# Collecting the expert outputs inside the tile loop of a two-layer transformer with two expert stages

## The diff under test

The gathers of expert outputs move into the loop's time: token rows get 24 buffers in place of 8, and all token gathers are issued ahead of the output gathers, which go to buffers of their own and to freed token buffers. They are ordered by choice, the lowest slots first, and each choice waits only for as many stores as a table, worked out from the slots, says. The output array is first filled with zeros. All eight shared up blocks run before the one-hots' products; the gates move from GpSimd to VectorE, and all shared down-projections stand behind the loop. The one-hots are made for eight choices at a time, and ScalarE multiplies the token numbers in. The second half's router weights are worked out after the token numbers. Behind the loop, outputs are mixed for two token tiles in turn, and six of the eight tiles are normalised by ScalarE and added by GpSimd.

```diff
-SHARED_AT = {OUT1 + TB: (0, 1), ROUTE + 1: (2,)}
-SILU_AT = {NORM6: (0, 1), ROUTED_EXP: (2,)}
-LATE = 6
-LEFT = 4
+SHARED_AT = {OUT1: (0,), OUT1 + TB: (1, 2), ROUTE + 1: (3,)}
+AT_ONCE = 3
 NSB = SH * HS // P
+UP_BANK = (0, 2, 4, 0, 2, 0, 2, 0)
+UP_AFTER = {3: 0, 4: 1, 5: 3, 6: 4, 7: 5}
...
+RING = 24
...
+        XGR = [XG[:, r, :] for r in range(U)] + [vf[:, r * D:(r + 1) * D] for r in range(RING - U)]
+        wqf = wq_sb[:, :, :].rearrange("p k c -> p (k c)")
+        CG = [wqf[:, r * D:(r + 1) * D] for r in range(6)] + [wo_sb[:, r, :] for r in range(KT)] + \
+             [XGR[(NTILE - RING + r) % RING] for r in range(RING)]
...
+            sp.wait_ge(s_zero, 1)
+            sp.dma_start(y_dram.rearrange("(n p) d -> p n d", p=P),
+                         PR[:, 1, 0, 0:D].unsqueeze(1).broadcast_to([P, NTILE, D])).then_inc(s_zeroed, 16)
...
+            pool.memset(PR[:, 1, 0, 0:D], 0.0).then_inc(s_zero, 1)
...
             for b in range(B):
                 pool.wait_ge(s_hd[b], 16)
             pool.wait_ge(s_idx, 1)
             for i in range(NTILE):
-                if i >= U:
-                    pool.wait_ge(s_tx, i - U + 1)
-                pool.indirect_dma_start(out=XG[:, i % U, :], out_offset=None, in_=h_dram,
+                if i == U:
+                    pool.wait_ge(s_wk, 1)
+                if i >= RING:
+                    pool.wait_ge(s_tx, i - RING + 1)
+                pool.indirect_dma_start(out=XGR[i % RING], out_offset=None, in_=h_dram,
                                         in_offset=bass.IndirectOffsetOnAxis(ap=tok_of[:, i:i + 1], axis=0)
-                                        ).then_inc(s_gx[i % U], 16)
-            pool.wait_ge(s_tx, NTILE)
-            for r in range(4):
-                pool.wait_ge(s_st[r], 16 * NTILE // 4)
-            for n in range(NC):
-                if n >= U:
-                    pool.wait_ge(s_mx, n - U + 1)
-                pool.indirect_dma_start(out=XG[:, n % U, :], out_offset=None, in_=y_dram,
+                                        ).then_inc(s_gx[i % RING], 16)
+            pool.wait_ge(s_last, 1)
+            for j in range(NC):
+                k, c = TOPK1 - 1 - j // NT, j % NT
+                if c == 0:
+                    _, stored = nc.values_load_multi_w_load_instructions(
+                        TABS[k:k + 1, 0:1], engines=[mybir.EngineType.Pool], min_val=16, max_val=16 * NTILE // 4)
+                    for r in range(4):
+                        pool.wait_ge(s_st[r], stored[0])
+                    pool.tensor_tensor(unread[:, k:k + 1], unread[:, k:k + 1], unread[:, k:k + 1], ALU.add)
+                if j >= OWN:
+                    pool.wait_ge(s_tx, NTILE - RING + j - OWN + 1)
+                n = c * TOPK1 + k
+                pool.indirect_dma_start(out=CG[j], out_offset=None, in_=y_dram,
                                         in_offset=bass.IndirectOffsetOnAxis(ap=slotu[:, n:n + 1], axis=0)
-                                        ).then_inc(s_yg[n % U], 16)
+                                        ).then_inc(s_yg[c], 16)
+            for c in range(NT - 2):
+                pool.wait_ge(s_hn, c + 1)
+                pool.tensor_tensor(X[:, c, :], X[:, c, :], H[:, c, :], ALU.add).then_inc(s_tfin, 1)
...
+            def shared_up(u, parts=(0, 1)):
...
                 w = WSGU[:, u % NSB, :]
-                for part in range(2):
+                for part in parts:
                     for kt in range(KT):
                         w0 = (part * KT + kt) * P
-                        mm = pe.matmul(bank(2 * (u % 2) + part), w[:, w0:w0 + P], XT[:, u // NSB, kt, :],
+                        mm = pe.matmul(bank(UP_BANK[u] + part), w[:, w0:w0 + P], XT[:, u // NSB, kt, :],
                                        start=(kt == 0), stop=(kt == KT - 1))
-                mm.then_inc(s_gu, 1)
+                if parts[-1]:
+                    mm.then_inc(s_gu, 1)
...
+            def shared_down(c):
+                for n in range(NSB):
+                    mm = pe.matmul(bank(c // 2)[:, c % 2 * D:(c % 2 + 1) * D],
+                                   SACT[n][c // TB][:, c % TB * P:(c % TB + 1) * P], WSD[:, n, :],
+                                   start=(n == 0), stop=(n == NSB - 1))
+                mm.then_inc(s_sd, 1)
...
+            shared_up(4, (0,))
...
-            shared_up(3)
+            shared_up(4, (1,))
+            for u in (5, 6, 7):
+                shared_up(u)
...
-                if n == 9:
...
-                pe.wait_ge(s_lo1, n + 1)
+                if n % (2 * TOPK1) == 0:
+                    pe.wait_ge(s_lo1, n // (2 * TOPK1) + 1)
+                    pe.wait_ge(s_named, n // TOPK1 + 2)
                 mm = pe.matmul(bank(5)[:, 0:NTILE], LO1[n // (NC // 2)][:, n % (NC // 2), :], HI1[:, n, 0:NTILE],
                                start=(n == 0), stop=(n == NC - 1))
             mm.then_inc(s_tok, 1)
-            for u in range(LEFT, LATE):
-                shared_up(u)
...
+            pe.wait_ge(s_sg, 2 * NSB)
...
-            pe.wait_ge(s_ye, NTILE)
-            pe.wait_ge(s_gt, NSB)
-            for c in range(TB):
-                shared_down(c)
-            for u in range(LATE, 2 * NSB):
-                shared_up(u)
-            pe.wait_ge(s_gt2, 2 * NSB - LEFT)
-            for c in range(TB, NT):
+            pe.wait_ge(s_gt, 2 * NSB)
+            for c in range(NT):
                 shared_down(c)
...
-                did(sc.activation((RA, RB)[u % 2][:, :], bank(2 * (u % 2)), ACT.Silu))
-                did(sc.activation(SACT[u % NSB][u // NSB], bank(2 * (u % 2) + 1), ACT.Copy), s_sg)
+                if u < AT_ONCE:
+                    did(sc.activation(SACT[u % NSB][u // NSB], bank(UP_BANK[u]), ACT.Silu), s_sg)
+                else:
+                    did(sc.activation(SACT[u % NSB][u // NSB], bank(UP_BANK[u]), ACT.Silu))
+                    did(sc.activation(UPART[u], bank(UP_BANK[u] + 1), ACT.Copy), s_sg)
...
+            sc.wait_ge(s_zeroed, 16)
...
-            for u in range(3, LATE):
+            def name_tokens(g):
+                sc.wait_ge(s_hi1, g + 1)
+                for c in (2 * g, 2 * g + 1):
+                    ones = HI1[:, TOPK1 * c:TOPK1 * (c + 1), 0:NTILE]
+                    did(sc.activation(ones, ones, ACT.Copy, scale=tokid[:, c:c + 1]), s_named)
+            for u in range(AT_ONCE, 2 * NSB):
                 shared_silu(u)
+                if u == 5:
+                    name_tokens(0)
+                if u == 6:
+                    name_tokens(1)
+                    name_tokens(2)
+            name_tokens(3)
+            routed_exp(1)
+            sc.preload_act_table_set("silu_and_others")
...
-            sc.wait_ge(s_a, NTILE)
-            for u in range(LATE, 2 * NSB):
-                shared_silu(u)
-            rstd_of(7, 0)
-            for i in range(TB):
-                sc.wait_ge(s_tvar, i + 1)
-                root(mv[:, TB + i, 1:2], rstd[:, TB + i:TB + i + 1], eps_sb[:, 0:1], s_trstd)
+            sc.preload_act_table_set("natural_log_exp_and_others")
+            for g in range(NT // 2):
+                t = slice(2 * g, 2 * g + 2)
+                sc.wait_ge(s_tvar, g + 1)
+                root(mv[:, t, 1], rstd[:, t], eps_sb[:, 0:1], s_trstd)
+                if g < NT // 2 - 1:
+                    settle()
+                    for c in (2 * g, 2 * g + 1):
+                        did(sc.activation(nb[:, c:c + 1], nmean[:, c:c + 1], ACT.Copy, scale=rstd[:, c:c + 1]))
+                    settle()
+                    for c in (2 * g, 2 * g + 1):
+                        did(sc.activation(H[:, c, :], H[:, c, :], ACT.Identity, bias=nb[:, c:c + 1], scale=rstd[:, c:c + 1]), s_hn)
...
+            def shared_gate(u):
+                sact = SACT[u % NSB][u // NSB]
+                dv.wait_ge(s_sg, u + 1)
+                did(dv.tensor_tensor(sact, sact, bank(UP_BANK[u] + 1) if u < AT_ONCE else UPART[u], ALU.mult), s_gt)
...
+                if step == TURN3 and b:
+                    for u in range(AT_ONCE):
+                        shared_gate(u)
...
+                if step == ROUTED_EXP and b == 0:
...
-            for n in range(NC):
-                did(dv.tensor_scalar(HI1[:, n, 0:NTILE], iota16[:, 0:NTILE], hi[:, n:n + 1], tokid[:, n // TOPK1:n // TOPK1 + 1],
-                                     ALU.is_equal, ALU.mult))
-                did(dv.tensor_scalar(LO1[n // (NC // 2)][:, n % (NC // 2), :], iota16[:, :], lo[:, n:n + 1], None,
-                                     ALU.is_equal), s_lo1)
...
+            G1 = 2 * TOPK1
+            for g in range(NC // G1):
+                n = slice(g * G1, (g + 1) * G1)
+                half = slice(g * G1 % (NC // 2), g * G1 % (NC // 2) + G1)
+                did(dv.tensor_tensor(HI1[:, n, 0:NTILE], iota16[:, 0:NTILE].unsqueeze(1).broadcast_to([P, G1, NTILE]),
+                                     hi16[:, n].unsqueeze(2).broadcast_to([P, G1, NTILE]), ALU.is_equal), s_hi1)
...
```

(143 more changed lines are left out.)

88 lines of the change are left out of this document (30 added, 58 removed).

## The program it belongs to

```python
logits = flat @ router_w
scores = jax.nn.softmax(logits, axis=-1)
_, topk_idx = jax.lax.top_k(logits + router_bias, K)          # K = 4, E = 64, F = 64
topk_scores = jnp.take_along_axis(scores, topk_idx, axis=-1)
topk_scores = topk_scores / topk_scores.sum(axis=-1, keepdims=True)
comb = jnp.zeros((n, E)).at[jnp.arange(n)[:, None], topk_idx].set(topk_scores)
g = jax.nn.silu(jnp.einsum('nd,edf->nef', flat, wg))
u = jnp.einsum('nd,edf->nef', flat, wu)
routed = jnp.einsum('ne,nef,efd->nd', comb, g * u, wd)
sg = jax.nn.silu(jnp.einsum('nd,sdh->nsh', flat, swg))        # 2 shared experts, 256 wide
su = jnp.einsum('nd,sdh->nsh', flat, swu)
shared = jnp.einsum('nsh,shd->nd', sg * su, swd)
return routed + shared                                        # then x + layernorm(...)
```

## Where the time went without the edit

| | |
|---|---|
| time, median of 3 runs | 635.83 us (634.85 to 645.76) |
| profiled execution: time | 632.5 us |
| its span | 630.7 us |
| busy, share of the span | TensorE 72%, VectorE 54%, ScalarE 37%, GpSimd 28% |
| chain that ended last | TensorE 54%, VectorE 21%, ScalarE 8%, GpSimd 4% |
| TensorE busy from 467 to 567 us | 99.76 of 100 us, at granted clock 1.00 |
| GpSimd busy from 467 to 567 us | 50.0 of 100 us |
| TensorE busy from 434 to 449 us | 7.45 of 15 us, at granted clock 0.53 |
| TensorE busy from 592 to 631 us | 8.8 of 39 us, at granted clock 0.63 |

### One profiled run, no edit

The page is one execution under the profiler, slowest core; times in us unless marked ns, Lnnn a source line. Parts: engine busy times, 40 slices in busy tenths (PEclk is TensorE's granted clock), DMA queues, the critical chain, the costliest instruction groups (busy, mean ns, idle before and its releaser), DMA issues.

```text
span 630.7 us, 8797 instructions
## 1 busy us (share of the span) xinstructions
PE 457.0 (72%) x2581; PEld 293.0 (46%) x2581; DVE 339.3 (54%) x1150; ACT 234.6 (37%) x473; POOL 178.9 (28%) x275
## 2 busy tenths in 40 slices
PE   2876859988773858778195778875869999999400
PEld 1543334435342554354154434542358888885300
DVE  6377597652636652513654335359636666672445
ACT  2322134444750534526143844241034344330315
POOL 5111002222320122212022412011366555504751
PEclk9887765578877879878587978867699999999775
DMA  6000010000000000000000200796135555524332
GB/s 206 17 1 1 1 51 1 2 2 0 1 2 0 0 2 1 18 1 1 0 1 2 99 1 2 276 383 207 31 104 162 164 163 160 164 93 126 105 103 67
DMA packets 29766, 42.82 MB, mean 68 GB/s; under 512 B 3616, under 2 KB 21024, under 8 KB 29728
## 3 DMA queue, kind: packets, MB, share of 16 engines
q1 hardware_dynamic: 25120, 29.74, 14.0%
q0 software_dynamic: 4608, 12.59, 7.9%
HBM read 31.83 MB, written 10.49 MB: 67 GB/s over the span
## 4 chain that ended last, share of the span: by engine, by line
PE 54%; DVE 21%; ACT 8%; issue 8%; POOL 4%; another core or an unknown queue 2%; DMA 2%; SPq 0%; DVEq 0%; ACTq 0%; POOLq 0%
PE PSUM L686 10%; PE PSUM L987 9%; PE PSUM L630 5%; PE PSUM L977 5%; PE PSUM L700 3%; PE PSUM L812 3%; PE PSUM L658 3%; DVE st L1266 2%; POOL QP L612 2%; PE PSUM L968 2%; DVE H L1276 2%; PE PSUM L623 2%; PE PSUM L636 2%; PE PSUM L848 2%
## 5 line engine op out<-in xcount | busy, mean ns | idle before, releaser
L1077 ACT ACTIVATE PR<-PSUM 128x1024 f32<-128x1024 f32 (+1 forms) x96 | 81.3, 880 | 74.5 <-PE PSUM L700 74.3
L565 POOL TENSOR_SCALAR_AFFINE_SELECT PR<-PR 128x256 f32<-128x256 f32 x128 | 52.7, 427 | 162.5 <-ACT PR L1077 161.9
L602 POOL DMA_INDIRECT QP<-tokens,tok_of x64 | 60.6, 947 | 56.1 <-PE PSUM L968 31.4
L1346 DVE CUSTOM_DVE_ANT_0 XN<-PSUM,XN 128x128 f32<-128x128 f32 (+3 forms) x128 | 55.9, 487 | 33.6 <-PE PSUM L658 33.6
L987 PE MATMUL PSUM<-arena,QP 128*128 x256 | 66.0, 380 | 3.3 <-ACT QP L1226 2.9
L686 PE MATMUL PSUM<-PR,VA 128*32 128x256 f32 (+3 forms) x512 | 57.4, 540 | 12.2 <-DVE XT L1395 9.7
L700 PE MATMUL PSUM<-QT,KTr 64*128 64x128 f32 (+7 forms) x256 | 46.0, 427 | 13.3 <-ACT PR L1077 10.7
L987 PEld LDWEIGHTS PSUM<-arena,QP 128*128 128x128 f32 x256 | 48.2, 190 | 10.3 <-issue 3.9
L433 POOL TENSOR_TENSOR QP<-QK,QP 128x128 f32<-128x128 f32 (+1 forms) x16 | 9.4, 590 | 147.4 <-ACT QP L426 80.1
L658 PE MATMUL PSUM<-KTr,QT 32*128 32x128 f32 (+3 forms) x128 | 37.5, 512 | 12.9 <-DVE mx L1346 12.5
L630 PE MATMUL PSUM<-wq_sb,XT 128*128 128x512 f32 x64 | 41.7, 787 | 6.3 <-DVE QK L1328 3.8
(11 more groups left out here) (238 smaller groups left out, 827.8 us busy)
## 6 DMA issues: line engine op xcount, KB each, us to landing
arena<-in_wgu SPq DMA_DIRECT2D x4, 2048.0 KB, 16.0
expert_outputs<-QP SPq DMA_DIRECT2D x64, 128.0 KB
arena<-in_wd SPq DMA_DIRECT2D x2, 2048.0 KB, 16.5
wq_sb<-in_wqkv SPq DMA_DIRECT2D x2, 768.0 KB, 5.4
X<-in_x SPq DMA_DIRECT2D x2, 512.0 KB, 4.2
QP<-in_wsgu SPq DMA_DIRECT2D x1, 1024.0 KB, 5.2
tokens<-XN SPq DMA_DIRECT2D x2, 512.0 KB, 13.0
QP<-tokens,tok_of POOLq DMA_INDIRECT x64
```

The lines of the kernel that those rows point to most:

```text
L565: ins = pool.affine_select(diag, diag, [[0, 2], [1, P]], ALU.is_ge, 0.0, base=0, channel_multiplier=-1)
L602: pool.indirect_dma_start(out=XG[:, i % U, :], out_offset=None, in_=h_dram, in_offset=bass.IndirectOffsetOnAxis(ap=tok_of[:, i:i + 1], axis=0)
L1077: did(sc.activation(PR[:, n % PSLOTS, 2 * half:2 * half + 2, 0:WIDTH[chunk]], PSUM[:, 2 * half:2 * half + 2, 0:WIDTH[chunk]], ACT.Exp, sca ...
L1346: did(dv.tensor_tensor_reduce(MSK[m % 2][:, 0:nk], o[:, 0:nk], MASKQ[:, S - nk:S], op0=ALU.add, op1=ALU.max, scale=1.0, scalar=NEG, accum_ ...
```

## Forecast, written ahead of the run

The prediction took TensorE to bound the tile loop, unchanged. 30 us off the tail and 6 ahead of the loop gave 36 to 38 us off 635.8: 598 us, 586 to 612 in 8 of 10.

## On the chip

Change in run time: +1.4%.

The changed kernel took 646.97 us (median of 10 runs, 640.68 to 653.7), the kernel before 636.22 us beside it. Four of the ten runs after (about 653 us) and two of the ten before (646 and 649 us) fell in a slower state that either kernel can meet, and the ratio of the others is 1.0143, 95% interval 1.0111 to 1.0176. It is 1.4% slower. Its profiled execution took 645.26 us, with a span of 643.5 us.

A forecast was written before the change was run, and what follows sets the result against it.

The forecast's parts named there:

- The stage ahead of the loop gives about 6 us: Ahead of the tile loop: shared blocks leave, one-hots shorten, late weights and gates give back 2 to 4 us; 6 us gained.
- Its own terms for the one-hots: Ahead of the loop: 32 one-hots of each kind cost 9.3 and 7.8 us; eight long operations 8 us, about 5 less.
- The tail behind the loop shrinks from 62 to 32 us: Behind the last matmul of the loop: only down-projections, mixing, root, normalising and a store remain, 30 us less than before.
- The down-projections were put at 18.5 us: Behind the loop: shared down-projections, 9.4 us for one half and the same for the other, 18.5 in all.
- nearly done at its end: In the tile loop: the 32 gathers formerly issued behind it, 1.25 us apart, should be nearly done when it ends.
- The zeroing of 8.4 MB could land late: Before the first attention: ScalarE waits for zeroing, or later loads are held up over 50 us; 650 us; slower: 0.02.
- The loop stays at 1.6 us per tile: Tile loop: TensorE is busy for nearly all of it, so its 1.6 us per tile was expected to stay.
- GpSimd was counted as half idle: In the tile loop: GpSimd is half idle, so the gathers from behind the loop can be issued there.

## Afterwards

### Why the prediction was wrong

It said 36 to 38 us faster, from 635.8 to 598 us, and the kernel became 1.4% slower (646.97 us).

- *The stage ahead of the loop gives about 6 us.* Right: the first transpose came 8.8 us earlier, with one-hots of 7.6 us where 8 were expected. (Its own terms for the one-hots, 17.1 and 8 us, differ by 9 and not by the 5 it counted.)
- *The tail behind the loop shrinks from 62 to 32 us.* Right in size, but by luck in part: it is 28.3 us. The down-projections were put at 18.5 us and took 16.4. But it is so short only because the loop had become long. With the loop back at 110 us by a short addition after each gather, 6 of the 32 output gathers had been issued when it ended, and the tail was 62.6 us. The statement that they would be nearly done at its end did not count GpSimd's work: 96 gathers at 1.25 us are 120 us, and the loop has 110. How many would be left without the additions in a loop of 110 us, no run shows.
- *The zeroing of 8.4 MB could land late.* It did not: it took 26.0 us to land, and ScalarE's first exponential of the attention came at 92.95 us (93.03 before).
- *The loop stays at 1.6 us per tile.* This step failed, and it decides the outcome. The loop took 164.3 us and not 109.4. GpSimd was counted as half idle, and its gathers as free for the other engines. Before the change the gathers in the loop followed TensorE at 1.63 us, since they had 8 buffers. With 24 buffers, and with output gathers of their own, they come 1.25 us apart in series, and after some 11 gathers of the first series, and 3 to 5 of the later ones, the loop nearly stops until 2 to 5 us after the series.

The main cause of the slower time is therefore the close succession of GpSimd's gathers, which holds up the engines that compute: +54.9 us in the loop against -42.2 us at its two ends. It is shown by undoing it alone: with an addition of 0.46 us after each gather, which brings them to 1.6 us apart, the loop took 110.2 us and the kernel 626.73 us (medians) instead of 646.97, though its gathers ended later. With the token gathers kept 8 tiles ahead the first gap went, and the loop lost the time in one series of 32 output gathers instead (TensorE busy in 13.8 of 41 us). In a kernel that leaves the computation out, matmuls without any wait fell to one in 2.80 us beside such a series, and VectorE and ScalarE, handing a tile to and fro, from 0.6 to 1.40 us a round; TensorE's rounds beside plain loads at 248 to 264 GB/s stayed at 1.6 us.

The profile before held a sign of it. The gathers that filled the 8 buffers came 1.25 us apart, and at 462 to 467 us the chain had pauses of 2.85 us ("issue") and 1.12 us. The prediction made nothing of them. VectorE's wait of 10.3 us from 596 us on, beside another series of gathers, may be the same; that was not tried.

What is held up stays open. In the kernel without the computation TensorE's instructions, with nothing to wait for, and VectorE's copies, 0.8 us after ScalarE had ended, came at the same instants, 1.40 us apart; so the hold-up is not TensorE's alone, and the common step suggests something that these engines share. Whether instructions come late or the signals between engines, and which path of the chip they share with the gathers, the runs do not show. The clock is not the cause: a round of one transpose took 2.8 us at granted clock 1.00, as long as a matmul without any wait took at 0.50. One rival is untested: all runs come with a recorded span and clock, so none shows whether the hold-up is there when nothing is recorded. The Trainium skill, page "DMA: Bandwidth & Descriptors", section "SWDGE vs HWDGE vs iDMA", says that GpSimd writes the descriptors of its transfers into rings in SBUF, and that VectorE, in one of its modes, locks it out of there. No run here shows such a lock, and it would hold up GpSimd, whose gathers kept coming 1.25 us apart there, and not the engines that were measured to be late.

### What to carry to other kernels

Gathers on GpSimd are not free for the rest of the core when they follow each other without a pause: check in a timeline whether the other engines keep their rate through the longest series (not in a mean over it: 80 rounds in 65 us hid a step from 0.6 to 1.40 us a round), and pace the series (by the consumer's progress, or by a short operation after each gather) before giving it more buffers. When work moves into a stage that another engine bounds, count the moved work against that stage's length first, here 96 gathers of 1.25 us in 110 us. A gap that the chain of waits calls "issue" or "unknown" is worth a run in which the busiest other engine is slowed down on purpose.

### What the runs showed of the hardware

In the kernels without the computation, TensorE ran at full rate through the first 13 to 22 gathers of a series (16 us with matmuls without a pause, 27.5 us with one transpose in each round), and then at one weight load or matmul in 1.40 us. VectorE and ScalarE, handing a tile to and fro, kept 0.6 us a round for 27.6 us and then fell to 1.40. In the tile loop it took 11 gathers at the start, and 3 to 5 later on. The change from harmless to harmful lies between 1.6 and 1.25 us per gather of 128 rows of 1 KB, as far as series of 40 and 96 gathers show it. Plain loads of the same size from the same engine, 0.53 us apart, did no harm to TensorE's rounds in 49 us.
